# Three id slots, an earlier weight split, and a last half whose z is built in two steps, in a one-core DLRM kernel

**Profile.** How to read it: one execution, slowest core, us unless ns; L and a number is a source line. 1 busy time by engine, 2 the same in 40 slices (tenths; PEclk the granted TensorE clock), 3 DMA queues, 4 the chain that set the end, 5 groups by cost and what they waited for, 6 DMA issues and landing times.

```text
span 359.6 us, 14584 instructions
## 1 busy us (share of the span) xinstructions
PE 325.3 (90%) x6336; PEld 304.4 (85%) x6336; DVE 266.3 (74%) x783; ACT 176.4 (49%) x280; POOL 247.9 (69%) x264
## 2 busy tenths in 40 slices
PE   0866799987999999999999999999999999997696
PEld 0856688876999999998999999998999999997585
DVE  3999978995988669867888678876985789712331
ACT  2555546372425645465445653564447453464214
POOL 4777777777777777777777777777777777775000
PEclk9999999996999999999999999999999999998999
DMA  8999533465422833273334632283326532441230
GB/s 192 265 256 243 150 107 120 128 203 157 114 74 95 227 81 98 67 244 104 102 72 160 188 98 71 66 249 95 94 71 209 139 97 67 145 100 48 67 80 0
DMA packets 33741, 46.26 MB, mean 129 GB/s; under 512 B 20300, under 2 KB 23628, under 8 KB 33677
## 3 DMA queue, kind: packets, MB, share of 16 engines
q1 hardware_dynamic: 24420, 27.49, 26.6%
q0 software_dynamic: 8192, 16.79, 17.6%
q10 hardware_dynamic: 1065, 1.04, 0.9%
HBM read 38.21 MB, written 7.09 MB: 126 GB/s over the span
## 4 chain that ended last, share of the span: by engine, by line
PE 70%; DVE 17%; DMA 5%; issue 4%; SPq 2%; ACT 1%; DVEq 0%
PE select_ps L688 34%; DVE onehot L541 12%; PE gram_ps L717 12%; PE mlp_ps L732 8%; PE turn_ps L702 7%; PE mlp_ps L744 4%; PE mlp_ps L734 3%; DVE tab_lo L514 2%; DMA ids_sb<-in_ids_cols 2%; SPq L279 1%; DMA z_dram<-gram_sb 1%; DMA half_dram<-gram_sb 1%; DMA late<-z_dram 1%; PE gram_ps L832 1%; DVE gram_sb L553 1%
## 5 line engine op out<-in xcount | busy, mean ns | idle before, releaser
L366 POOL DMA_INDIRECT rows_sb<-in_tbl,idx x256 | 247.0, 965 | 81.3 <-issue 76.6
L541 DVE TENSOR_SCALAR onehot<-ids_sb,row_ids_f 125x256 fp32r<-125x256 int32 x640 | 199.8, 383 | 19.7 <-DMA ids_sb<-in_ids_cols 13.9
L688 PE MATMUL select_ps<-onehot,tab_hi 125*128 125x256 f32 x640 | 166.7, 297 | 20.7 <-DVE tab_lo L514 10.8
L688 PE MATMUL select_ps<-onehot,tab_lo 125*128 125x256 f32 x640 | 159.8, 286 | 0.0
L688 PEld LDWEIGHTS select_ps<-onehot,tab_hi 125*128 125x128 f32 x640 | 124.5, 194 | 26.5 <-issue 21.4
L688 PEld LDWEIGHTS select_ps<-onehot,tab_lo 125*128 125x128 f32 x640 | 124.8, 195 | 0.0
L404 ACT COPY xt<-turn_ps 128x512 f32<-128x512 f32 (+1 forms) x65 | 79.5, 1227 | 28.8 <-PE turn_ps L702 25.6
L393 ACT COPY xt<-select_ps 128x256 f32<-128x256 f32 x50 | 33.8, 695 | 55.5 <-PE select_ps L688 44.9
L717 PEld LDWEIGHTS gram_ps<-xt 128*27 128x27 f32 x4096 | 43.8, 105 | 19.5 <-issue 10.8
L717 PE MATMUL gram_ps<-xt 128*27 128x27 f32 x4096 | 52.6, 193 | 8.0 <-issue 4.2
L702 PE MATMUL turn_ps<-ident,rows_sb 128*128 128x128 f32 x256 | 40.7, 282 | 0.0
(11 more groups left out here) (81 smaller groups left out, 272.8 us busy)
## 6 DMA issues: line engine op xcount, KB each, us to landing
ids_sb<-in_ids_cols SPq DMA_DIRECT2D x21, 384.0 KB
z_dram<-gram_sb SPq DMA_DIRECT2D x7, 864.0 KB, 4.4
rows_sb<-in_tbl,idx POOLq DMA_INDIRECT x256, 2.5
xt<-in_tbl SPq DMA_DIRECT2D x7, 448.0 KB
late<-z_dram SPq DMA_DIRECT2D x84, 26.0 KB
ids_sb<-in_ids_cols SPq DMA_DIRECT2D x17, 128.0 KB, 7.7
x_sb<-in_dense_t SPq DMA_DIRECT2D x8, 128.0 KB
late<-in_w SPq DMA_DIRECT2D x4, 256.0 KB
```

Of the source, the lines that this page charges most:

```text
L366: gp.indirect_dma_start(out=rows_sb[:, h % 2, f, :], out_offset=None, in_=gathered_tables[f], in_offset=bass.IndirectOffsetOnAxis(ap=idx[: ...
L541: ins = dve.tensor_scalar(onehot[:, (c0 + c) % RING, :], ids_sb[0:VP, n % 2, k % IDS_PART, :], row_ids_f[:, int(k == NS - 1), r:r + 1], No ...
L688: mm = pe.matmul(select_ps[:, s % 2, 0:COLS], tab[:, VAT[k] + r, :], onehot[:, (c0 + c) % RING, :], start=(r == 0 and tab is tab_hi), stop ...
```

**Starting point.**

| | before |
|---|---|
| median of three runs (lowest to highest) | 361.54 us (360.41 to 362.17) |
| the profiled execution | 361.37 us, its span 359.6 us |
| PE busy | 325.3 us, 90% of the span |
| DVE busy | 266.3 us, 74% |
| ACT busy | 176.4 us, 49% |
| POOL busy | 247.9 us, 69% |
| PE busy in 11 to 42 us, 42 to 82 us | 23.98 of 31.00, 35.27 of 40.00 |
| PE busy in 122 to 162 us, 282 to 322 us | 40.00 of 40.00, 39.94 of 40.00 |
| PE busy in 322 to 341 us, 341 to 359.6 us | 13.52 of 19.00, 14.81 of 18.60 |
| gathers: number, mean busy, median from issue to landing | 256, 965 ns, 2.5 us |

**Reference program.**

```python
e = jnp.stack([tbl_k[ids[:, k]] for k in range(26)], axis=1)
combined = jnp.concatenate([dense[:, None, :], e], axis=1)         # 2048 x 27 x 128
interactions = jnp.einsum('bfd,bgd->bfg', combined, combined)
z = jnp.concatenate([dense, interactions[:, iu, ju]], axis=1)      # iu, ju: the 351 pairs
h = jnp.concatenate([z, dense], axis=1)                            # 607 columns
h = jnp.maximum(h @ W_top1 + b_top1, 0.0)                          # 512
h = jnp.maximum(h @ W_top2 + b_top2, 0.0)                          # 256
y = h @ W_top3
```

**Modification.**

- The order of features becomes dense, 12 gathered tables, 10 selected ones, and the last 4 gathered ones. The pairs of the first 23 features (253) fill chunks of 127 and 126, the pairs with the last four (98) the third chunk; before there were three chunks of 117. `z_dram` and `half_dram` are each two tensors, so that every store is two.
- Ids have three slots; the parts of a turn hold 1, 3, 3 and 3 tables. In turn 0 the ids of table 0 are the first load, then the gather indices of the first half alone.
- ScalarE makes the high part of the three z weights at the end of turn 0, VectorE the low part ahead of the second gram copy of turn 1.
- In turns 0 and 1 TensorE selects the next turn's table 0 ahead of the end of the grams. VectorE copies the first gram of a turn ahead of the split of z.
- In the last half the 23 first features are multiplied with one another before the last four tables are needed, and the products with the last four follow (`late_grams`), with their own copy, store and reads.

The core of the diff:

```diff
-    PARTS = [(k, min(k + IDS_PART, NS)) for k in range(0, NS, IDS_PART)]
+    PARTS = [(max(k - IDS_PART, 0), k) for k in range(1, NS + 1, IDS_PART)]
...
-            sp.dma_start(idx[:, :, :], idx_in_order).then_inc(idx_in, DMA)
             load_one(0)
-            load_one(1)
+            sp.dma_start(idx[:, 0:1, :], idx_in_order[:, 0:1, :]).then_inc(idx_in[0], DMA)
             for k in range(1, NS):
+                load_one(k)
                 load_table(k)
-                if k + 1 < NS:
-                    load_one(k + 1)
+                if k == 2:
+                    sp.dma_start(idx[:, 1:HALVES, :], idx_in_order[:, 1:HALVES, :]).then_inc(idx_in[1], DMA)
...
-            write_half(0)
-            read_half(0, runs)
-            read_half(1, runs[0::2])
+            write_half_main(0)
+            sp.dma_start(half_dram[1][0], gram_half[:, 0, FM:F, :]).then_inc(half_out[0], DMA)
+            sp.wait_ge(half_out[0], 2 * DMA)
+            read_half(0, runs[:NR // 2])
+            write_half_main(1)
+            read_half(0, runs[NR // 2:])
+            sp.wait_ge(half_out[1], DMA)
+            read_half(1, runs[0:NR:2])
+            sp.wait_ge(late_out, DMA)
+            read_half(1, runs[NR::2])
...
-                    if i == 1 and k in (1, 2, 3, 5, 6, 8):
-                        weight_hi((1, 2, 3, 5, 6, 8).index(k))
+                    if i == 0 and k >= NS - ZC:
+                        weight_hi(k - (NS - ZC))
+                    if i == 1 and k in (4, 5, 7):
+                        weight_hi((4, 5, 7).index(k) + ZC)
...
                     make_onehot(i, 2)
+                    if i == 1:
+                        for c in range(ZC):
+                            weight(c)
                     copy_gram(2 * i - 2, 1)
...
+                copy_gram(2 * i, 0)
                 if i:
                     split_z(i - 1)
-                copy_gram(2 * i, 0)
...
+                if i < 2:
+                    turn_rows(2 * i + 1, 0)
+                    grams(2 * i, 0, 0)
+                    select(i + 1, 0)
+                    turn_rows(2 * i + 1, 1)
+                    grams(2 * i, 0, 1)
+                    turn_rows(2 * i + 1, 2)
+                    return
...
-                    layer1(i - 1, 0)
                     grams(2 * i, 1, 0)
                     turn_rows(2 * i + 1, 2)
+                    grams(2 * i, 1, 1)
+                    layer1(i - 1, 0)
+                    grams(2 * i + 1, 0, 0)
+                    grams(2 * i + 1, 0, 1)
                     layer1(i - 1, 1)
-                    grams(2 * i, 1, 1)
+                    grams(2 * i + 1, 1, 0)
+                    grams(2 * i + 1, 1, 1)
+                    turn_rows(2 * i + 1, 3)
                     layer1(i - 1, 2)
-                    turn_rows(2 * i + 1, 3)
-                    turn_rows(2 * i + 1, 4)
+                    late_grams(0)
+                    layer1(i - 1, 3)
+                    late_grams(1)
...
+            def late_grams(piece):
+                if piece == 0:
+                    pe.wait_ge(turned_copied, HALVES * GROUPS)
+                    pe.wait_ge(gram_copied, 4 * TURNS - 1)
+                s = (HALVES - 1) % SLOTS
+                for q in range(piece * HQ, (piece + 1) * HQ):
+                    for j in range(NJ):
+                        mm = pe.matmul(gram_ps[j * QUAD:j * QUAD + F, 0, q * GROUP:(q + 1) * GROUP],
+                                       xt[:, s, j * QUAD + q, :], xt[:, s, j * QUAD + q, FM:F], start=True, stop=True,
+                                       tile_position=(0, j * QUAD))
+                if piece == 1:
+                    mm.then_inc(gram_ready, 1)
```

More of the change, by code:

```diff
@@ L20 @@
 IDS_PART = 3
+IDS_SLOTS = 3
 DMA = 16
@@ L43, in pair_order, with all_pairs @@
     return blocks, pairs
+def all_pairs(F):
+    FM = F - GROUP
+    return pair_order(FM)[1] + [(f, g) for g in range(FM, F) for f in range(g)]
 def build_dlrm(nc, dense_t, idx_in_order, ids_cols, gathered_tables, selected_tables, w1, b1, w2, b2, w3, out):
@@ L48, in build_dlrm @@
     NG, NS = len(gathered_tables), len(selected_tables)
-    R = 1 + NG
-    F = R + NS
+    F = 1 + NG + NS
+    FM = F - GROUP
+    R = FM - NS
     N1, N2 = w1.shape[1], w2.shape[1]
@@ L60, in build_dlrm @@
     PIECE = HQ // 2
-    ZC = -(-NPAIR // P)
-    ZP = NPAIR // ZC
+    NM = FM * (FM - 1) // 2
+    ZN = [-(-NM // 2), NM // 2, NPAIR - NM]
+    ZC, ZP = len(ZN), max(ZN)
+    ZAT = [sum(ZN[:c]) for c in range(ZC)]
     U = C1 + C2 + 1
@@ L67, in build_dlrm @@
     VT = sum(VC)
-    assert D == P and B == TURNS * COLS and NPAIR == ZC * ZP and all(t.shape[0] == VP * c and c % 2 == 0 for t, c in zip(selected_tables, VC))
+    assert D == P and B == TURNS * COLS and ZP <= P and all(t.shape[0] == VP * c and c % 2 == 0 for t, c in zip(selected_tables, VC))
     SLOT = max(VC) * D
@@ L72, in build_dlrm @@
     JOBS = NS + WEIGHTS
-    PARTS = [(k, min(k + IDS_PART, NS)) for k in range(0, NS, IDS_PART)]
+    PARTS = [(max(k - IDS_PART, 0), k) for k in range(1, NS + 1, IDS_PART)]
     NPART = len(PARTS)
     assert NPART == 4 and NG == GROUPS * GROUP and GROUPS == 4
[L77 to L84, removed]
     runs, at = [], 0
-    for e0, n in pair_order(F)[0]:
+    for e0, n in pair_order(FM)[0]:
         while n:
[L89 to L92, removed]
+            c = int(at >= ZN[0])
+            m = min(n, (ZN[0], NM)[c] - at)
+            runs.append((False, e0, FM + 1, m, c, at - ZAT[c]))
+            e0, n, at = e0 + m * (FM + 1), n - m, at + m
+    NR = len(runs)
+    for g in range(GROUP):
+        runs.append((True, g, GROUP, FM + g, ZC - 1, sum(FM + k for k in range(g))))
+    chunk_runs = [sum(r[4] == c for r in runs) for c in range(ZC)]
     SIZES = [VC[k] // 2 for k in range(NS) for h in range(2)] * TURNS
@@ L158, in build_dlrm @@
         small_in = sem("small_in")
-        idx_in = sem("idx_in")
+        idx_in = [sem(f"idx_in{s}") for s in range(2)]
         stage_in = [sem(f"stage_in{s}") for s in range(STAGES)]
@@ L171, in build_dlrm @@
         x_placed = sem("x_placed")
-        ids_one = [sem(f"ids_one{s}") for s in range(2 * IDS_PART)]
-        ids_in = [sem(f"ids_in{s}") for s in range(2)]
-        gathered = [[sem(f"gathered{a}_{g}") for g in range(GROUPS + a)] for a in range(2)]
+        ids_one = [sem(f"ids_one{k}") for k in range(NS)]
+        ids_in = [sem(f"ids_in{s}") for s in range(IDS_SLOTS)]
+        gathered = [[sem(f"gathered{a}_{g}") for g in range(GROUPS)] for a in range(2)]
         onehot_ready = sem("onehot_ready")
@@ L194, in build_dlrm @@
         y_out = sem("y_out")
-        z_dram = nc.dram_tensor("z_dram", (P, F, QT), F32, kind="Internal").ap()
-        half_dram = nc.dram_tensor("half_dram", (2, P, F, QUAD), F32, kind="Internal").ap()
+        z_dram = [nc.dram_tensor(f"z_dram{n}", (P, n, QT), F32, kind="Internal").ap() for n in (FM, GROUP)]
+        half_dram = [nc.dram_tensor(f"half_dram{n}", (2, P, n, QUAD), F32, kind="Internal").ap() for n in (FM, GROUP)]
         out_turn = out.rearrange("(i a j q) o -> i j a (q o)", a=2, j=NJ, q=QUAD)
@@ L206, in by_unit, with z_rows @@
             return ap.rearrange("d (p c) -> d c p", c=c)
+        def z_rows(dram, run):
+            late, off, step, n, _, _ = run
+            d, q = dram[int(late)], dram[0].shape[-1]
+            return bass.AP(tensor=d.tensor, offset=d.offset + off * q, ap=[[step * q, n], [QUAD * (GROUP if late else FM) * q, NJ], [1, q]])
         def stage(k):
@@ L218, in table_parts @@
             return tab[:, VAT[k]:VAT[k] + VC[k], :].rearrange("v c d -> v (c d)")
-        split_of = [(by_unit(weight_stage(c, ZP), C1), w1z_hi[:, c, :, :], w1z_lo[:, c, :, :]) for c in range(ZC)]
+        split_of = [(by_unit(weight_stage(c, ZN[c]), C1), w1z_hi[0:ZN[c], c, :, :], w1z_lo[0:ZN[c], c, :, :]) for c in range(ZC)]
         split_of += [(by_unit(weight_stage(0, P), C1), w1x_hi[:, :, :], w1x_lo[:, :, :])]
@@ L240, in load_ids @@
                 k0, k1 = PARTS[n]
[L241 to L244, removed]
-            def load_one(k):
[L247 to L251, removed]
+                p = (i - 1) * NPART + n
+                if p >= IDS_SLOTS:
+                    pi, pn = divmod(p - IDS_SLOTS, NPART)
+                    sp.wait_ge(onehot_ready, unit(pi + 1, PARTS[pn][1], 0))
+                else:
+                    sp.wait_ge(onehot_ready, unit(0, min((p + 1) * IDS_PART, NS - 1), 0))
+                sp.dma_start(ids_sb[:, p % IDS_SLOTS, 0:k1 - k0, :],
+                             ids_cols[i:i + 1, k0:k1, :].to_broadcast([P, k1 - k0, COLS])
+                             ).then_inc(ids_in[p % IDS_SLOTS], DMA)
+            def load_one(k):
+                at = k if k < NS - 1 else IDS_PART - 1
+                if at != k:
+                    sp.wait_ge(onehot_ready, unit(0, IDS_PART, 0))
+                sp.dma_start(ids_sb[:, at // IDS_PART, at % IDS_PART, :], ids_cols[0:1, k, :].to_broadcast([P, COLS])
```

(110 more changed lines are left out.)

54 lines of the change are left out of this document (27 added, 27 removed).

**Outcome.** New time over old: 1.0157, so slower.

The changed kernel takes 368.12 us (median of five runs, 365.80 to 368.58) against 361.54 us before: 1.57% slower, ratio 1.0157 with a 95% interval of 1.0105 to 1.0208. The profiled execution of after has a span of 365.2 us, 5.6 us more than before (359.6 us).

A forecast was written before the change was run, and what follows sets the result against it. TensorE was taken to be busy without a break in the middle turns, so only the ends could gain: turn 1's gain mostly swallowed by gathers, z at the end about 3.5 us sooner. 361.5 - 4 = 357.5 us, range 354.5 to 360.8.

The forecast's parts named there:

- run without a wait from 5 us on and aren't touched: GpSimd's gathers: said to keep their times, the last of the third group starting at 323.64 us, of all at 328.96 us.
- what turn 1 gains: Start of the kernel: TensorE 3 to 5 us earlier at the last turn, mostly swallowed by the gathers.
- the 2.5 us of landing: Last gathers: 0.95 us each plus a median landing of 2.5 us, third group there at about 327 us, fourth at 332.4.
- VectorE about 1.5 us sooner: Start: VectorE waits 5.04 us for the first ids; loading ids first should start it about 1.5 us sooner.
- The weight splits: Turn 1: three splits of 1.08 us each, moved into VectorE's 2.92 us wait for a gram, free about 2.9 us.
- 3 to 5 us up to the last turn: Start's gains from earlier ids and moved splits: TensorE should reach the last turn 3 to 5 us earlier.
- The middle turns: Between the two ends: TensorE busy without a break, its matmuls left alone, so no time can come from there.
- 3.5 us from the split last half: End: grams start behind the third group at about 329.6 us, so z is complete about 3.5 us sooner.
- the main store: End: the 3.20 us store of the last half's grams, to leave from 334.3 us on instead of 341.66.
- near 346: End: when z of the last half is complete, with eight reads issued before the main store and as many behind.
- The way to the other side: Strongest slower case, 364 us: ScalarE's turn 0 weight wait stalls copies, and small reads eat the rest; slower had chance 0.09.
- longer queues of small reads at the end: Second half of the slower case: these queues eat the rest of the gain, giving 364 us; slower had chance 0.09.

**Why the prediction was wrong.**

It forecast 357.5 us, 4 us faster; measured were 368.12 us, 6.6 us slower (ratio 1.0157, interval 1.0105 to 1.0208).

**The main cause.** The gathers are the wall of this kernel, for TensorE cannot go on before their rows are there, and the change moved the wall back and sent TensorE into it. 256 indirect loads go out one by one, 0.95 us each and 0.30 us apart, some 324 us from the first to the last, and TensorE needs their rows in this order. The change put the ids of table 0 ahead of the gather indices; the first gather started at 7.61 us instead of 5.08 us, and from the end of turn 1 on TensorE waited for gathers, 7.4 us in nine waits, where it had no such wait before. Putting that one order of loads into the old kernel made it 1.26% slower (interval 0.48 to 2.04%); loading all indices first again brought the changed kernel's ratio from 1.0157 to 1.0088, and exchanging only its first two loads to 1.0047. And leaving 8 of the 256 gathers out of the changed kernel, with TensorE's work as it was, brought it from 1.0157 to 0.9922: no wait for a gather was left. The kernel before without the same 8 gathers came to 0.9938. So apart from the gathers the change neither costs nor gains a time that can be told from noise, and the 4 us that were forecast are not there even without the wall.

**The step that failed.** The prediction said that the gathers "run without a wait from 5 us on and aren't touched". The first half of that is right for the kernel before, and it had drawn the right conclusion, that the wall would swallow most of what turn 1 gains. But the diff does touch them: their indices became the second load. The load was made 16 times smaller, and was still later. VectorE could start on the ids of table 0 5.7 us after their issue, in the old place and in the new one; behind them the indices kept GpSimd idle until 7.61 us. With the two loads exchanged and nothing else, the first gather started at 4.64 us and the kernel took 364.56 us, where the kernel before took 362.9 us on the same chip. A smaller slip: the prediction added a gather's 0.95 us to the 2.5 us of landing, which count from the issue; of the 63rd group, which TensorE waited for, the rows were there 2.62 us after the start of the last gather.

**The start.** "VectorE about 1.5 us sooner" was 0.48 us: the ids were issued 0.47 us sooner and took as long. The weight splits moved into VectorE's wait for a gram filled it, as said. But the prediction let TensorE keep 3 to 5 us up to the last turn. With 8 gathers left out of both kernels, the change had TensorE 3.1 us ahead at the 24th of the 64 groups of gathered tables, and 1.4 us at the 56th (turned at 288.33 us with the change, at 289.73 us without it). The middle turns, which the prediction counted as left alone, took 1.7 us more with the change (158.86 against 157.18 us from group 24 to group 56), with no wait for a gather and a clock of 1.00 in both; by what, stays open.

**The wall's other share.** With all indices first the changed kernel is still 0.88% slower (interval 0.51 to 1.26%) than before, and waits 6.0 us for gathers. Its trace shows two more delays: from the first gather to the 224th it takes 284.70 us (283.34 before), and the rows of the 224th, which TensorE waits for, are turned 3.92 us after its start (2.80 before), while two parts of ids, in the new order of their loads, are on their way and the DMA engines are 0.81 to 0.92 busy (0.12 to 0.40 before). No run separated these two from each other.

**The end.** The prediction expected 3.5 us from the split last half, from the path of z: store, small reads, last products. That term was wrong, because the sum followed that path and left out what TensorE itself has to do meanwhile. Before, TensorE waited only 0.73 us for that z; there was no more to gain from its coming sooner. And it came no sooner: the main store left at 340.56 us and not at 334.3, for layer 1 and pauses stand between the grams; the products with the last four tables, with layer 1 among them too, were done at 347.8 us, and their store and reads completed z at 354.9 us, not near 346 (350.0 before; counted from group 56, 59.7 us against 58.8). TensorE did not wait for it even so: it works without a long wait from 331 to 357 us, with 2.8 us of added products for the last four tables and with pauses of 0.6 to 1.2 us inside the grams. With 8 gathers left out of both kernels, the new end took 67.67 us from group 56 on and the old one 67.47 us: TensorE is idle 3.1 us less in the new one and busy 3.3 us more. The end did not make the kernel slower by its plan, either: with all indices first, the new end took 67.94 us in the trace. In the profiled execution of the change as it stands it took 70.06 us, and most of that difference is the clock: the same products of the last dense features and of layer 2 took 5.99 us there at a granted clock of 0.75 (347 to 353.8 us), and 4.51 us at 1.00 with all indices first. What lowered the clock there was not found: just ahead of it TensorE paused 0.74 and 0.88 us in the products with the last four tables, but with all indices first it paused 0.73 and 0.88 us there and the clock stayed at 1.00.

**The way to the other side** that the prediction named, ScalarE stalled by late weights in turn 0, did not come to bear: ScalarE waits longer for tables (18.6 us in the first 90 us, 12.5 before), but TensorE's waits for ScalarE between 42 and 90 us are 1.1 us in all (2.0 us before). Its other half, longer queues of small reads at the end: z was late, at 354.9 us, but TensorE did not wait for it.

**What to carry to other kernels.**

An engine with no waits that issues one transfer after another is a second critical path, even where the bounding engine never waits for it: lay the distance between its transfers and their use beside each other for the whole run, and see whether it shrinks. Here it shrank by about 1.2 us a turn and ended at 2.8 us, so a gain ahead of it was worth little, and a first gather 2.6 us later cost the old kernel 2.7 us (365.6 against 362.9 us). When loads are reordered, ask of every load that is moved back who starts behind it; and where a path is shortened, add up what the busy engine still has to do before the shorter path can count.

**What the runs showed of the hardware.**

- A load's place in its queue mattered more than its size. The indices of all halves (128 KB), first in the queue, let the first gather start at 5.08 us; those of one half (8 KB), issued 0.47 us later behind 128 KB of ids, at 7.61 us; the same 8 KB first in the queue, at 4.64 us.
- TensorE pauses inside long series of grams with nothing in the profile to wait for: once 1.94 us in the last half of the kernel before, and 1.15, 1.14, 0.74 and 0.88 us in the changed one. These come back at the same places in other runs, between 0.6 and 2.4 us long. One of 2.31 us in turn 1 of the kernel before did not come back when eight gathers were left out. What they are was not tried.
- A gather's own time varies: most take 0.95 us, single ones up to 1.97 us, and in turn 1 (the third and fourth half) the 32 gathers and their gaps took 40.71 us before, 41.78 us after and 41.96 us with all indices first.
